# A causal attention and gated FFN kernel: the maxima's transposition moved ahead of V's first product, POOL's split of the maxima ahead of two masks, one semaphore for each half of the shift rows

## The diff under test

The two transfers of a group's shift rows count on a semaphore each. Exponential tile 0 waits for the first half's alone and tile 1 for the second half's; ACT's copy waits for both, as before. On PE the transposition of the next group's split maxima goes ahead of V's first piece instead of behind it. On POOL the split of the maxima goes ahead of the masks of key blocks 3 and 1, where it stood behind them and ahead of the mask of block 2. The operations and their sizes are unchanged.

```diff
-        shift_in = [sem("shift_in0"), sem("shift_in1")]
+
+        shift_in = [[sem(f"shift_in{i}{r}") for r in range(ROW_TILES)] for i in range(2)]
...
-                                 mT[24 * r:24 * r + 24, g % 2, :]).then_inc(shift_in[g % 2], 16)
+                                 mT[24 * r:24 * r + 24, g % 2, :]).then_inc(shift_in[g % 2][r], 16)
...
                 for j, after in ((0, 4), (3, 8), (1, 8), (2, 10)):
 
-                    if j == 2 and exists(b, g + 2):
+                    if j == 3 and exists(b, g + 2):
                         shift_parts(b, g + 2)
...
-                wait(act, shift_in[g % 2], b * 64 + 32 * ((g - 2) // 2 + 1))
+                for r in range(ROW_TILES):
+                    wait(act, shift_in[g % 2][r], b * 32 + 16 * ((g - 2) // 2 + 1))
...
-                if k == 0:
-                    wait(pe, shift_in[g % 2], b * 64 + 32 * (g // 2 + 1))
+                if k < ROW_TILES:
+                    wait(pe, shift_in[g % 2][k], b * 32 + 16 * (g // 2 + 1))
...
                 exp_tile(b, g, 2)
 
-                values(b, g - 1, 0)
                 if exists(b, g + 1):
                     wait_free(pe, b, "shift", g)
                     transpose_shift(b, g + 1, at("shift", g))
+                values(b, g - 1, 0)
                 if first:
                     down_last(LAST_DOWN[1])
                 exp_tile(b, g, 3)
```

## The computation

```python
B, S, dim = 8, 512, 128          # 16 heads of 8, float32
xn = layernorm(x)
Q, K, V = split(xn @ w_qkv)      # 16 heads
Q, K = apply_rope(Q), apply_rope(K)
attn = einsum('bqhd,bkhd->bhqk', Q, K) * 8 ** -0.5
attn = softmax(where(causal, attn, -1e9))
s = einsum('bhqk,bkhd->bqhd', attn, V) @ w_proj + b_proj
h = silu(xn @ wg.T) * (xn @ wu.T)          # hidden size 384, weights from int32
g = silu(h @ wd.T)
return x + s * g
```

## Where the time went without the edit

| what | value |
|---|---|
| median of three runs | 318.34 us (318.27 to 318.64) |
| the profiled execution | 318.96 us, span 316.9 us |
| PE busy | 305.2 us (96%) |
| DVE busy | 269.2 us (85%) |
| ACT busy | 249.7 us (79%) |
| POOL busy | 192.5 us (61%) |
| share of PE in the chain that ended last | 81% |

### Its profile

The page is one execution under the profiler, slowest core; times in us unless marked ns, Lnnn a source line. Parts: engine busy times, 40 slices in busy tenths (PEclk is TensorE's granted clock), DMA queues, the critical chain, the costliest instruction groups (busy, mean ns, idle before and its releaser), DMA issues.

```text
span 316.9 us, 10650 instructions
## 1 busy us (share of the span) xinstructions
PE 305.2 (96%) x3463; PEld 163.7 (52%) x3463; DVE 269.2 (85%) x385; ACT 249.7 (79%) x503; POOL 192.5 (61%) x369
## 2 busy tenths in 40 slices
PE   5999999999899999999999999999999999999995
PEld 5576567376374645444555445545544545445332
DVE  4989858688887999999999989999999999999314
ACT  2677874555445799999899898999999989999962
POOL 6313462445621289988856865875685685595682
PEclk9999999999999999999999999999999999999999
DMA  7910678617521634553664573464255353351122
GB/s 208 257 36 0 166 181 252 162 39 200 150 51 44 163 100 116 158 131 102 184 162 96 173 204 92 108 183 119 57 151 147 80 152 94 106 164 54 43 68 68
DMA packets 39042, 39.78 MB, mean 126 GB/s; under 512 B 6966, under 2 KB 28902, under 8 KB 39014
## 3 DMA queue, kind: packets, MB, share of 16 engines
q1 hardware_dynamic: 38870, 39.35, 46.8%
q10 hardware_dynamic: 144, 0.07, 0.1%
HBM read 20.43 MB, written 18.58 MB: 123 GB/s over the span
## 4 chain that ended last, share of the span: by engine, by line
PE 81%; DVE 5%; SPq 5%; issue 3%; DMA 3%; ACT 2%; POOL 1%; POOLq 0%; DVEq 0%
PE o_ps L1146 23%; PE bank L1100 13%; PE m_ps L1123 12%; PE m_ps L1119 6%; PE bank L1044 5%; PE m_ps L1063 4%; PE m_ps L1070 4%; SPq L331 2%; PE m_ps L1080 2%; PE o_ps L1070 2%; PE m_ps L1078 2%; PE bank L1087 2%; PE bank L1063 2%; PE bank L1170 2%; DMA QK<-scratch 1%
## 5 line engine op out<-in xcount | busy, mean ns | idle before, releaser
L754 ACT ACTIVATE PT<-bank 128x512 f32<-128x512 f32 x320 | 167.2, 602 | 12.4 <-PE bank L1100 10.7
L519 POOL TENSOR_SCALAR_AFFINE_SELECT PT<-PT 128x512 f32<-128x512 f32 x128 | 79.2, 634 | 41.2 <-ACT PT L754 41.2
L1100 PE MATMUL bank<-QK 51*128 51x384 bf16 (+3 forms) x512 | 97.2, 298 | 1.2 <-ACT PT L754 0.7
L1146 PE MATMUL o_ps<-PT,Vb 128*32 128x512 f32 (+3 forms) x1024 | 88.4, 441 | 0.2 <-issue 0.2
L866 DVE TENSOR_REDUCE rmax<-m_ps 128x2 f32<-128x1024 f32 x64 | 75.6, 1220 | 6.2 <-PE m_ps L1123 5.6
L1123 PE MATMUL m_ps<-QK 48*128 48x384 bf16 (+3 forms) x512 | 75.3, 296 | 0.0
L868 DVE TENSOR_REDUCE rmax<-m_ps 128x2 f32<-128x768 f32 x64 | 61.0, 954 | 5.2 <-PE m_ps L1123 4.7
L1100 PEld LDWEIGHTS bank<-QK 51*128 51x128 bf16 x512 | 39.4, 94 | 36.7 <-ACT PT L754 24.7
L1119 PE MATMUL m_ps<-fall,pick 64*128 64x128 bf16 (+1 forms) x640 | 56.2, 208 | 1.6 <-DVE rmax L866 0.8
L471 POOL TENSOR_TENSOR parts<-rest,parts 128x1024 bf16<-128x1024 f32 (+1 forms) x8 | 19.8, 2472 | 35.2 <-ACT parts L670 35.2
L1119 PEld LDWEIGHTS m_ps<-fall,pick 64*128 64x128 bf16 x640 | 28.3, 94 | 24.2 <-issue 9.4
(11 more groups left out here) (125 smaller groups left out, 387.6 us busy)
## 6 DMA issues: line engine op xcount, KB each, us to landing
QK<-scratch SPq DMA_DIRECT2D x64, 192.0 KB, 3.7
stage<-ropc SPq DMA_DIRECT2D x14, 256.0 KB, 2.0
scratch<-parts SPq DMA_DIRECT2D x8, 384.0 KB, 3.9
scratch<-parts SPq DMA_DIRECT2D x16, 192.0 KB, 3.8
scratch<-parts SPq DMA_DIRECT2D x24, 128.0 KB, 2.5
scratch<-parts SPq DMA_DIRECT2D x8, 256.0 KB, 3.6
FT<-stage SPq DMA_DIRECT2D x7, 256.0 KB, 3.6
SU<-rstage SPq DMA_DIRECT2D x7, 256.0 KB, 3.3
```

The costliest lines, as they stand in the source:

```text
L519: nc.gpsimd.affine_select(out=blk, in_=blk, compare_op=ALU.is_ge, fill=0.0, base=0, pattern=[[0, GH], [1, P]], channel_multiplier=-1).then ...
L754: nc.scalar.activation(dst, src, ACT.Exp, scale=SCALE).then_inc(exp_done, 1)
L1100: last = nc.tensor.matmul(at("exp", g, k)[:, col:col + S - P * j], KA[at_row:at_row + rows, g, h // 2, P * j:P * (j + 1)], QA[at_row:at_ro ...
L1146: last = nc.tensor.matmul(bank[O_BANK][32 * c:32 * c + 32, P * j:S], Vb[:, j, half, c, gl, :], PT[:, gg % 2, c, KEY_COL[j]:KEY_COL[j] + S ...
```

## Expected

PE, DVE and ACT, all nearly full, were taken as tied in a loop through reduction, split and transposition. 31 steps x 0.65 us = 20 us on 318.3 us gave 338 us, between 326 and 346 us.

## Timing with the edit

New time over old: 1.0772, so slower.

The changed kernel took 343.0 us (342.33 to 343.78), against 318.41 us for the kernel before in the same session: a ratio of 1.0772, 95% interval [1.0744, 1.0801], or 24.6 us more. The granted clock is not the cause: it was 0.999 of the full 2.4 GHz in the profiled run before and 0.994 to 0.999 after, and a run at 0.999 still took 342.33 us.

What follows compares the result with a forecast made beforehand.

Steps and rivals of the forecast that it cites:

- what the change gives in return: Shift rows that land earlier and a semaphore for each half: they meet a wait of 0.2 us in all.
- the two overtaken masks: On POOL: they don't hold the split, which starts right behind DVE's reduction and can't end before about 207.5.
- shift rows landing earlier: Transfers of the shift rows: landing earlier meets a wait of 0.2 us in all.
- later masks: On POOL: they should stay off the path, since V's pieces that need them come in the following step.
- the forecast's way to a faster kernel: POOL's masks hold most other steps; split up to 1.2 us sooner, giving 316 us; chance of faster 0.08.
- the loss in each step: PE waits about 0.8 us for the split in the step shown; 0.65 us taken for each of 31 steps.
- The sum: 31 steps with a transposition x 0.65 us = 20 us, added to 318.3 us for 338 us.
- the discount: Loss taken as 0.65 us a step, as some steps come to the transposition later and wait less.
- DVE's later start on the next maxima: V's piece, 1.06 us, stands between transposition and products for DVE, which would resume about 0.9 us later.

## Review

### Why the kernel became slower, and where the prediction was off

**The main cause.** The kernel became 24.6 us slower because PE's program now comes to the transposition of the maxima about 0.7 us before they are ready (it waited 28 times, 19.9 us in total), with no work in between. With PE's order alone changed the kernel took 342.45 us; with everything changed but PE's order it took 318.53 us, against about 318.5 us before and 343.0 us after. In the old order V's first piece, 1.06 us of products that depend on nothing recent, stood just there.

**Two waits, one behind the other.** V's piece had covered more than the split. Its first cover is POOL's split: it ends about 1.4 us after DVE's last reduction of a group, and after the change PE's transposition waits for it 28 times, for 19.9 us. The second is ACT: the transposition writes into the PSUM bank of exponential tile 0, which ACT empties only then. With the split cut to one of its four operations the changed order still took 329.75 us, and PE then waited for ACT 25 times, for 7.7 us; with the same short split and the old order it took 317.3 us. So of the order's 24.5 us about 12 go away with the split's length, and about 12 do not. The traces tell where these lie. The table gives, as means over 30 steps in us, the times from the start of exponential tile 2's product to the start of what follows, and the length of a step:

| kernel | to the transposition | to V's piece | to exponential tile 3 | step |
|---|---|---|---|---|
| before | 1.24 | 0.32 | 1.41 | 6.32 |
| changed | 1.09 | 1.25 | 2.28 | 7.15 |
| short split, changed order | 0.65 | 0.82 | 1.84 | 6.74 |
| short split, old order | 1.20 | 0.32 | 1.37 | 6.30 |

With the short split V's piece starts 0.50 us later in the changed order than in the old one. Of these, 0.33 us pass before the transposition, with its wait for ACT, and 0.17 us between its start and that of V's products, under which it had lain before. A kernel with another bank for the transposition was not tried.

**Why nothing steps in.** While the transposition waited, V's piece was ready: in one step of the changed kernel its mask had been made by 224.37 us (a POOL operation of 0.67 us from 223.70), and ACT had emptied the output bank by 226.09; yet its products started at 227.54, after the transposition at 227.24. PE's products keep the order of the program. The Trainium skill, TensorE: Matmul & The Clock Gate, section "The mechanism", says that products start and end strictly in program order; the trace here agrees: in this step PE stood idle for 0.54 us ahead of the transposition, with V's products ready behind it.

**The step that was right: what the change gives in return.** The prediction said that the two overtaken masks are not what holds the split, that shift rows landing earlier meet a wait of only 0.2 us, and that later masks stay off the path. Over 30 steps the split had started 0.20 us behind the reduction on average, and with the split ahead of the masks it was 0.14 us; all 30 splits then waited for DVE, not for POOL's own work. So the forecast's way to a faster kernel, a split up to 1.2 us sooner in most steps, was not there: the latest had been 0.66 us behind the reduction. With POOL's new order and both semaphores kept and PE's order put back the ratio to the kernel before was 1.0002 [0.9988, 1.0015].

**The step that was mis-sized: the loss in each step.** The prediction read 0.8 to 0.9 us from one step, then took 0.65 us as the mean, 20 us in all, because some steps were thought to reach this point later and to wait less. Measured, a step went from 6.32 to 7.15 us, 0.83 us each over 29 steps. The sum fell short in two places. The trace before did not bear out the discount: over its 30 steps the split ended 0.68 us after the start of V's piece on average (from 0.04 us ahead of it to 1.27 us behind it), and the transposition can't start before that; in the changed kernel it started 0.77 us later than V's piece had (1.09 against 0.32 us in the table). And the transposition's own time had no term: it had lain under V's products, and now V's piece starts 0.16 us behind it. Together exponential tile 3 starts 0.87 us later behind tile 2, against 0.65 us in the sum. The forecast of 338 us was low by 5 us for it.

**The step that was right in its size and wrong in its reason: DVE.** The prediction gave DVE's later start on the next maxima, about 0.9 us, as the way in which the loss is passed on. DVE did start on maximum tile 2 of the next group 3.50 us after its last reduction instead of 2.46 us. But these 2.46 us had not been a wait: before, DVE reduced maximum tiles 0 and 1 in 2.36 us of them. And with V's piece moved behind the products that DVE waits for, DVE's wait there fell from 29.3 to 8.5 us and the kernel still took 342.9 us. At both places tried behind the transposition V's piece cost about its own time in PE's program.

### What to carry to other kernels

On an engine that works in program order, independent work ahead of an instruction that waits is not a delay of that instruction but its cover: before moving the waiting one forward, read from the trace when its inputs are ready, all of them (its data and the buffer that it writes). Size the wait that comes out by its mean over all steps of the trace before, not by one step and a guessed discount, and add the moved instruction's own time, which the filler hid as well. A wait that disappears behind the filler leaves almost nothing in the list of waits of PE's products, 0.3 us here; only the weight loads, with 10.5 us, hinted at it.

### What the runs showed of the hardware

A split of four POOL operations on only 16 columns takes about 1.3 us: each operation is busy for 0.20 to 0.22 us and the next starts some 0.35 us after it (225.93, 226.28, 226.63, 226.97), so about a third of the chain lies between the end of one operation and the start of the next, which waits for a semaphore that the first one raises. The mask behind the chain, which does not wait for its last operation, starts at 227.14, ahead of that operation's end at 227.19. And PE's busy time rose from 305.2 to 309.2 us with the same 3463 products while PE's share of the span fell from 96% to 90%: busy time of overlapping products is no measure of the work that PE did.
